# Zero transfer, evictions and plain TensorE products in the fronts of two expert stages

## The edit

One of the three zero transfers of a stage is issued behind the score stores instead of ahead of the first weights. On ScalarE the evictions of pairs 5 and 6 stand ahead of the first and second four exponentials. On TensorE four plain products follow each of the pairs 4 to 7, six instead of eight stand ahead of each of the four rank steps, and eight and four are added behind the first and second placement of slots.

```diff
-            for a in range(SUMS):
-                zero(a)
+            zero(0)
+            zero(1)
             fetch(0)
...
                 sp.dma_start(token_rows[:, hs, M:ROW], score[:, hs, 0:E]).then_inc(score_stored, 16)
+            for a in range(2, SUMS):
+                zero(a)
             fetch(1)
...
+            evict(5)
             exponent(0)
-            evict(5)
+            evict(6)
             exponent(1)
-            evict(6)
             evict(7)
...
                 if q >= 1:
                     logits(q - 1)
+                if q >= 4:
+                    keep_warm(4)
             logits(NT // 2 - 1)
...
             for q in range(4):
                 ts = slice(q * QUARTER, (q + 1) * QUARTER)
-                keep_warm(8)
+                keep_warm(6)
                 pe.wait_ge(mask_ready, q + 1)
...
             keep_warm(10)
             pick(0)
             place(0)
+            keep_warm(8)
             pick(1)
             place(1)
+            keep_warm(4)
             turn(0)
```

## The program it belongs to

```python
x = x + 0.5 * ffn(layernorm(x)); x = x + attention(layernorm(x)); x = x + 0.5 * ffn(layernorm(x))

def ffn(x):                                    # E = Z = 32, K = 8, CAP = 128
    scores = softmax(x @ w_cls.T)
    topk_idx = top_k(scores + bias, K)
    w = scores[topk_idx] / sum * 1.5
    routed = topk_idx < E
    # per expert: a buffer of up to CAP rows, in token order
    buf = zeros(E, CAP, H).at[ids_s, pos].set(x_exp[order], mode='drop')
    g, u = split(einsum('ech,ehf->ecf', buf, w_gate_up))
    y = einsum('eci,eih->ech', silu(g) * u, w_down)
    out = sum over k of (w_r * y_exp)          # back to the tokens
    return out * (1.0 + w_z.sum(-1))
```

## Where the time went without the edit

| | |
|---|---|
| median of 3 runs | 1664.1 us (1663.65 to 1666.55) |
| profiled execution | time 1666.37 us, span 1664.6 us |
| PE, DVE, ACT, POOL busy | 92%, 76%, 60%, 24% |
| first expert stage: first gather, first scatter, last scatter issued at | 43.60, 64.38, 141.73 us |
| first expert stage: last expert's result ready (ACT, L423) | 135.72 us |
| second: first gather, first scatter, last scatter issued at | 1537.17, 1557.96, 1633.89 us |
| second: last expert's result ready | 1625.39 us |
| granted TensorE clock, 40 to 50 and 50 to 60 us | 0.51, 0.64 |
| granted TensorE clock, 1510 to 1520, 1530 to 1540, 1540 to 1560 us | 0.56, 0.76, 0.78 |
| gate and up products of an expert (8), at 49.20 and at 61.81 us | 2.05 and 1.13 us |

### One profiled run, no edit

The page is one execution under the profiler, slowest core; times in us unless marked ns, Lnnn a source line. Parts: engine busy times, 40 slices in busy tenths (PEclk is TensorE's granted clock), DMA queues, the critical chain, the costliest instruction groups (busy, mean ns, idle before and its releaser), DMA issues. The chain is left out here.

```text
span 1664.6 us, 29128 instructions
## 1 busy us (share of the span) xinstructions
PE 1524.7 (92%) x9228; PEld 1286.5 (77%) x9228; DVE 1260.2 (76%) x2872; ACT 998.1 (60%) x2513; POOL 404.4 (24%) x339
## 2 busy tenths in 40 slices
PE   7792899999998999999989999999999999997890
PEld 6691588888886888888878888888788888885690
DVE  7554887878876878788778788887888887867654
ACT  4121767676766676766666667677767666754230
POOL 4773602020204020202140202011302011103782
PEclk9796999999999999999999999999999999998895
DMA  9887200000000000000000000000000000009788
GB/s 313 233 200 186 67 8 1 6 0 6 5 9 3 8 1 6 0 6 7 7 3 8 1 6 0 6 7 8 1 8 4 3 3 0 1 1 292 212 199 227
DMA packets 85252, 85.79 MB, mean 52 GB/s; under 512 B 8288, under 2 KB 82080, under 8 KB 85152
## 3 DMA queue, kind: packets, MB, share of 16 engines
q1 hardware_dynamic: 74016, 67.77, 13.0%
q0 software_dynamic: 11136, 16.78, 5.4%
HBM read 56.72 MB, written 27.82 MB: 51 GB/s over the span
## 5 line engine op out<-in xcount | busy, mean ns | idle before, releaser
L1313 PE MATMUL at_o<-at_pt,at_vv 128*128 128x512 f32 (+3 forms) x1920 | 496.9, 380 | 5.9 <-DVE at_pt L1461 5.4
L1286 PE MATMUL at_s<-at_kt,at_qt 128*128 128x512 f32 (+3 forms) x1920 | 482.1, 377 | 12.6 <-ACT at_prob L1188 10.3
L1195 ACT ACTIVATE at_pt<-at_t 128x512 fp32r<-128x512 f32 (+3 forms) x640 | 339.0, 537 | 240.5 <-PE at_t L1302 237.7
L1461 DVE TENSOR_TENSOR at_pt<-at_t,at_pt 128x512 fp32r<-128x512 f32 (+3 forms) x640 | 381.9, 606 | 110.5 <-ACT at_pt L1195 108.0
L1188 ACT ACTIVATE at_prob<-at_s,at_neg_max 128x512 f32<-128x512 f32 (+3 forms) x640 | 396.9, 627 | 113.9 <-DVE at_neg_max L1443 96.2
L1438 DVE TENSOR_REDUCE at_row_max<-at_s 128x1 f32<-128x512 f32 (+2 forms) x576 | 345.6, 618 | 82.1 <-PE at_s L1286 76.9
L1286 PEld LDWEIGHTS at_s<-at_kt,at_qt 128*128 128x128 f32 x1920 | 323.2, 191 | 55.1 <-ACT at_prob L1188 15.1
L1313 PEld LDWEIGHTS at_o<-at_pt,at_vv 128*128 128x128 f32 x1920 | 315.7, 190 | 53.0 <-DVE at_pt L1461 12.8
L1131 POOL TENSOR_TENSOR at_swapped<-at_swapped,at_sin 128x512 f32<-128x512 f32 x80 | 106.9, 1336 | 952.9 <-ACT at_swapped L1165 952.5
L1302 PE MATMUL at_t<-ident,at_prob 128*128 128x128 f32 x2176 | 331.0, 274 | 5.0 <-issue 3.6
L1302 PEld LDWEIGHTS at_t<-ident,at_prob 128*128 128x128 f32 x2176 | 262.8, 141 | 58.0 <-issue 6.7
(11 more groups left out here) (210 smaller groups left out, 1463.8 us busy)
## 6 DMA issues: line engine op xcount, KB each, us to landing
ffn_wgu<-in_L_ffn_w_gate_up_dram SPq DMA_DIRECT2D x16, 1024.0 KB, 6.5
ffn_acc_dram<-zeros SPq DMA_DIRECT2D x6, 2176.0 KB, 16.2
ffn_acc<-ffn_acc_dram SPq DMA_DIRECT2D x24, 512.0 KB, 8.7
ffn_wd<-in_L_ffn_w_down_dram SPq DMA_DIRECT2D x16, 512.0 KB, 8.3
ffn_row_dram<-ffn_xn SPq DMA_DIRECT2D x8, 512.0 KB, 8.9
x<-in_L_attn_x_dram SPq DMA_DIRECT2D x4, 512.0 KB, 5.8
at_wq_raw<-in_L_attn_w_aq_dram SPq DMA_DIRECT2D x16, 128.0 KB, 2.1
at_wo_raw<-in_L_attn_w_ao_dram SPq DMA_DIRECT2D x16, 128.0 KB, 2.0
```

The costliest lines, as they stand in the source:

```text
L1195: nc.scalar.activation(pt[:, item_no(i, j) % SLOTS, 0, c0:], t_bank[bank_of(kind, (what, which))][:, c0:], ACT.Copy).then_inc(t_hi, 1)
L1286: ins = pe.matmul(out, qt[:, qi, a * P:(a + 1) * P], kt[:, ki, k0:k1], start=m == 0, stop=m == 2 and ch < i)
L1313: ins = pe.matmul(o_bank[:, c0:], vv[:, vi, j, :], pt[:, slot, pi, c0:], start=m == 0 and j == 0, stop=m == 2 and j == NB * (i + 1) - 1)
L1461: dve.tensor_tensor(pt[:, slot, 1, c0:], t_bank[bank_of(kind, (what, which))][:, c0:], pt[:, slot, 0, c0:].bitcast(F32), ALU.subtract).the ...
```

## Expected

GpSimd's queue, nearly full from the first gather, was taken to end each stage as much earlier as its gathers and first scatter start: 5.3 us in the second and 2.7 in the first, together 8, forecast 1656.5 us (1651.5 to 1661.5).

## Measured

Run time stayed within half a per cent, down by 0.4%.

| | before | changed |
|---|---|---|
| median (range), 6 runs each | 1664.18 us (1663.65 to 1666.55) | 1657.66 us (1656.41 to 1659.72) |
| ratio to before, 95% interval | | 0.996 (0.9951 to 0.997) |
| profiled execution, time and span | 1666.37, 1664.6 us | 1656.41, 1654.6 us |

The change takes 6.5 us off. The forecast of 1656.5 us lies 1.2 us from the median, and it came out for another reason than it gave.

What follows compares the result with a forecast made beforehand.

Steps and rivals of the forecast that it cites:

- Attention is untouched.: Attention, between the expert stages: the change was taken to leave it alone, so no gain was counted there.
- Moved transfer: Second stage: one zero transfer holds SyncE's queue 7.56 us; behind the scores, these land near 1530 and the indices become the limit.
- the first gather 5 us earlier: Second stage: with the ranks 2.9 us earlier and the score wait gone, the first gather starts 5 us earlier.
- all of: First stage: the gather starts 4.7 us after its indices, and the moved transfer could give all of it.
- a stage ends about as much earlier as its gathers start: Both stages: GpSimd's queue is nearly full from the first gather, so earlier gathers and first scatter shorten the stage about equally.
- this contention: The zero transfer competing with the first gathers; named as a less harmful way to end slower, given no size.
- Evictions and ranks: Second stage: the earlier eviction removes VectorE's 4.17 us wait; less net products of 1.9 us, ranks come 2.9 us earlier.
- 1.9 us of products: TensorE ahead of the ranks: sixteen products added and eight taken away, at 0.235 us each, cost a net 1.9 us.
- Products behind the placements hold the clock: Second stage: they hold the clock through the first experts, saving perhaps 2.5 us on TensorE, which keeps up with earlier gathers.
- First stage 2.7 us earlier: First stage: the first scatter comes 2.7 us earlier, from 4.7 us possible at the gather and ranks about 2.4 us later.
- the added products delay the first stage's ranks: First stage: TensorE, not an eviction, paces the ranks, and the net products push them about 2.4 us later.

## Review

### Why the prediction had the time right and the cause wrong

The time was forecast as 1656.5 us (1651.5 to 1661.5) and measured as 1657.66 us. The main cause of the 6.5 us won is one that the prediction had excluded in its first sentence.

**"Attention is untouched."** This step failed. The code of attention is the same, its place in TensorE's program is not: twenty more plain products lie ahead of it. At each of the two returns to the top of attention's outer loop TensorE stood twice before (2.65 and 2.10 us at the first), and around the second stand the clock fell to half (mean 0.77 over 10 us). With the change it stands once at each. At the first return (2.35 us) the clock stays high; at the second it falls with one stand too, for a shorter time (mean 0.85 over 10 us, 0.66 before). Attention fell from 1330.84 to 1322.78 us, all of it in the two heads that hold these returns (74.02 and 73.30 to 68.83 and 70.39 us). The cause is shown from both sides. With twenty products put at the end of the first expert stage of the kernel before, where TensorE has over 30 us to spare, and nothing else changed, the kernel took 1658.79 us against 1665.72, ratio 0.9952 (0.9936 to 0.9969), attention 1322.54 us. With the change's products left out of the first stage alone, attention took 1329.94 us and the kernel 1663.17 us. Over all eight kernels profiled, attention took 1329.85 to 1330.84 us in the four with as many TensorE products ahead of it as before, and 1322.54 to 1324.92 us in the four with 8 or 20 more.

That the second stand is a fetch of instructions is the reading that fits, not one that a trace shows outright. The profile puts it down to "issue", and no packet of its instruction queues is tied to an engine. How many packets they moved doesn't tell the kernels apart: at the stands every kernel moved the same two of queue q8, and over 21 us it was 9 packets on all instruction queues before, 7 in the changed kernel and 8 without the products behind the placements, which gained as much. When they moved fits better.

In all eight kernels, at both returns, q8 moved a packet 2.8 to 3.4 us ahead of the end of the first stand and another within 0.7 us behind it; where there was a second stand, it ended 2.3 to 2.9 us after that other packet. So the second packet is moved in every kernel, and it seems that TensorE has to wait for it only where its instructions run out too soon behind the loop's top. Whether it is the loop's place among the blocks of instructions that counts, or where the longer program comes to lie in memory, no run separates. By the Trainium skill, page "Runtime: NRT & Kernel Launch", section "Instruction fetch mechanics", each engine's sequencer streams its instructions in blocks through its own DMA queue, and a taken branch to a block that isn't held "forces a DMA fetch of the target page before execution can continue". The trace agrees in that the stands come at the returns to the outer loop's top (at the returns of the inner loop TensorE never stands for as long as 0.7 us), and in that shifting the program removes one of them.

**Moved transfer: "the first gather 5 us earlier" in the second stage, "all of" 4.7 us possible in the first.** The queue did hold the gather, and the wait went over to the indices as forecast. It brought no time that can be measured: with this transfer alone moved the kernel took 1664.14 us against 1665.03, ratio 0.9994 (0.9984 to 1.0004), and with it alone put back the changed kernel kept its gain at 1658.80 us. The step that failed is that a stage ends about as much earlier as its gathers start. The rows of an earlier gather take longer to arrive. Where the first gather of the second stage did come 5.0 us earlier (the first stage's products left as before), its rows were used 8.1 us after it and not 4.4, so 1.4 us earlier, and the stage was 1.1 us shorter (163.28 against 164.42 us). In the first stage of the changed kernel it was 7.9 us and not 4.3, and with the transfer put back 4.3 us again. The prediction named this contention and left it out of the sum; which share the zero transfer has in it, and which the weights issued behind it, no run separates. GpSimd in turn stands longer for the first expert result to scatter, 3.86 and 3.88 us (2.60 and 1.94 us before). The Trainium skill, page "DMA: Bandwidth & Descriptors", section "Queues, rings and completion order", has each DMA engine take turns between the queues that have work; the longer way of the rows agrees with that.

**Evictions and ranks: VectorE's 4.17 us wait removed, the ranks 2.9 us earlier.** Right as a mechanism, but not in the changed kernel. There the wait is 0.47 us, yet VectorE reads the ranks 28.4 us after the stage's start against 28.0 us before, and the kernel with nothing but twenty products at the first stage's end has 0.70 us of wait as well. In both, the clock is low over the stage's first 10 us (mean 0.60, against 1.00 before): ScalarE's evictions wait for the slow transposes, and the square root that all normalization waits for is taken at 10.3 us and not at 6.8. So the last masks are late too (27.5 and 26.2 us, against 23.4 before). Where the first stage's products were left as before, the clock stayed high, and the ranks came 3.5 us and the gather 5.0 us earlier; with the evictions and the transfer alone, and all products as before, the ranks came 3.1 us earlier. In the changed kernel the gather came 1.1 us earlier.

**Products behind the placements hold the clock, 2.5 us.** Wrong. Eight of them took 3.11 us in the first stage, having themselves met the low clock, and the first expert's products still took 2.04 us. Without these products the kernel took 1659.23 us, 5.8 us under before where the changed kernel is 6.5 us under, which is no difference within the uncertainty.

**First stage 2.7 us earlier.** The changed kernel's trace has 3.1 us (last scatter 141.73 to 138.68 us), but one profiled execution doesn't carry that: the kernel without the products behind the placements, the same up to the first indices, had them ready 4.2 us later (41.4 against 37.2 us) and its last scatter at 140.27 us, 1.5 us earlier than before. With the transfer and evictions in place and all the first stage's products as before it was 1.1 and 1.5 us in two kernels. Whether the added products delay the first stage's ranks, as forecast, can't be told within this scatter.

The sum of 5.3 and 2.7 us was thus right by luck, as two errors made up for each other: it counted 8 us in the fronts, of which 2 to 3 us are there at best, and left out attention's 8.1 us. The second stage, which was to give 5.3 us, took 165.36 us and not 164.42. The steps as stated don't add up exactly either: a wait of 4.17 us less 1.9 us of products is 2.3 us and not 2.9; in the first stage 4.7 less 2.4 is 2.3 us and not 2.7; and 8 us off 1664.1 is 1656.1 us and not 1656.5.

### What to carry to other kernels

Where a kernel has hardware loops, instructions added or removed anywhere ahead of them on the same engine can change how long the way back to the loop's top takes, here by 6.6 to 8.1 us over two returns. So cut the span at stages before explaining a small difference, and look first at those that the diff doesn't touch. A control that adds the same number of instructions where the engine is idle tells such an effect from the change's own. A wait that shrank says nothing by itself; what it waited for has to come earlier, counted from the stage's start. An earlier transfer or gather is worth only what the next wait on the way to the stage's end leaves of it.

### What the runs showed that was not expected

- Plain products without any use, put where TensorE was idle, made the kernel 0.48% faster (ratio 0.9952). A shift by eight products (none behind the placements) and one by twenty did the same: the two heads that hold a return to the outer loop's top took 68.8 and 70.8 us, and 68.8 and 70.4 us.
- In all four kernels whose program ahead of attention was shifted, the clock fell to the low level within the second stage's first 3 us (mean 0.59 to 0.60 over its first 10 us, with the same work of TensorE before it); in all four that were not it stayed at 1.00 over these 10 us. The fall thus goes with the shift, as the stands do, and with second stages that are somewhat longer. The twenty products at the end alone show it; view by stretch from the second stage's start:

```profile
1492.10:1502.10 10.00, 9.06 (x47) 8.83 (x48) 6.96 (x34) 3.85 (x7) 1.78 (x1) 0.60 0.91 304
```

  Those second stages took 164.9 to 166.1 us, the others 162.8 to 164.8. Why the clock falls there is open; no run tried it.
- The first of the two stands stays in every kernel (2.2 to 2.8 us). Why, and whether a shift exists that removes it too, is open as well.
